# The kept part of a GRU state is made on VectorE instead of GpSimd, from the third graph on

### Which function is being tuned?

```python
x = x + gnn(layernorm(x), adj)
x = x + ffn(layernorm(x))

# gnn, A = (adj != 0)
for i in range(3):
    m = h @ weight[i]
    aggr = A^T m                      # per graph, 1024 x 1024
    gi = aggr @ w_ih.T + b_ih; gh = h @ w_hh.T + b_hh
    r = sigmoid(i_r + h_r); z = sigmoid(i_z + h_z)
    n = tanh(i_n + r * h_n)
    h = (1 - z) * n + z * h           # z * h is the "kept part"

# ffn: top 2 of 8 experts by gate scores
out = sum over chosen e of (gelu(x @ W1[e] + b1[e]) @ W2[e] + b2[e])
```

### What was edited?

From graph 2 on, GpSimd no longer calls `keep`, and VectorE issues the same multiplication itself, between the second step of the tanh's argument and what follows it. It signals the same semaphore. VectorE's wait for the turned input now stands for both halves of layer 0.

```diff
+        KEPT_FROM = 2
...
                     for c in range(2):
-                        keep(b, l, c)
+                        if b < KEPT_FROM:
+                            keep(b, l, c)
                         if b == LAST - 1 and l == 0 and c == 0:
                             scatter(b - 2, 2, 3)
...
                         nc.vector.tensor_tensor(rt[c][:, :], IN, rt[c][:, :], ALU.add).then_inc(t2_done, 1)
-                        if b == LAST:
+                        if b >= KEPT_FROM:
                             dve.wait_ge(z_done, n + 1)
-                            if l == 0 and c == 0:
+                            if l == 0:
                                 dve.wait_ge(prep_t, 4 * b + 4)
+                            if b == LAST and l == 0 and c == 0:
                                 for k in range(2):
                                     dve.wait_ge(y_stored[k], 16 * ((STRETCH[0][1] + 1 - k) // 2))
                             nc.vector.tensor_tensor(zh[c][:, :], zt[c][:, :], hidden(l, hT)[:, c, :], ALU.mult).then_inc(zh_done, 1)
```

### Where does the old version spend its time?

The page is one execution under the profiler, slowest core; times in us unless marked ns, Lnnn a source line. Parts: engine busy times, 40 slices in busy tenths (PEclk is TensorE's granted clock), DMA queues, the critical chain, the costliest instruction groups (busy, mean ns, idle before and its releaser), DMA issues.

```text
span 661.9 us, 12061 instructions
## 1 busy us (share of the span) xinstructions
PE 633.8 (96%) x3733; PEld 542.8 (82%) x3733; DVE 486.6 (74%) x1305; ACT 339.6 (51%) x728; POOL 339.3 (51%) x337
## 2 busy tenths in 40 slices
PE   8999999999999999999999998999999997999993
PEld 7787888777878878777886778999998777999993
DVE  5767787797698688779768886867764687984544
ACT  4436337337534733743663287666662336663440
POOL 2212322356636646654665832271723777777773
PEclk9999999999999999999999999999999999998998
DMA  9515613111511502231171116586541144653333
GB/s 323 182 40 160 223 64 113 79 52 49 207 44 56 215 16 88 103 129 48 47 217 34 56 41 216 147 236 202 172 134 48 53 116 129 183 153 85 94 91 107
DMA packets 71690, 78.61 MB, mean 119 GB/s; under 512 B 10174, under 2 KB 57676, under 8 KB 71628
## 3 DMA queue, kind: packets, MB, share of 16 engines
q1 hardware_dynamic: 63520, 62.69, 30.0%
q0 software_dynamic: 7168, 14.69, 7.6%
q10 hardware_dynamic: 940, 0.46, 0.3%
HBM read 56.71 MB, written 21.10 MB: 118 GB/s over the span
## 4 chain that ended last, share of the span: by engine, by line
PE 49%; POOL 17%; DVE 14%; issue 9%; ACT 6%; DMA 4%; POOLq 0%; DVEq 0%; SPq 0%
PE banks L1373 18%; POOL got L654 16%; PE banks L1366 13%; PE banks L1525 5%; PE banks L1495 5%; PE banks L1328 3%; DMA stage<-in_adj_dram 2%; PE banks L1349 2%; ACT xr L714 1%; ACT rt L783 1%; ACT rt L773 1%; DVE rt L1129 1%; DVE stats L883 1%; PE banks L1482 1%; DVE hT L1133 1%
## 5 line engine op out<-in xcount | busy, mean ns | idle before, releaser
L1366 PE MATMUL banks<-A,hN_hi 128*128 128x512 f32 x384 | 153.5, 400 | 0.8 <-issue 0.6
L1366 PE MATMUL banks<-A,hN_lo 128*128 128x512 f32 x384 | 150.2, 391 | 0.0
L635 POOL DMA_INDIRECT sorted_x<-xr,rows_now x112 | 117.1, 1046 | 54.1 <-issue 31.5
L654 POOL DMA_INDIRECT got<-sorted_y,slots x112 | 109.9, 981 | 55.9 <-issue 55.9
L622 POOL TENSOR_TENSOR zh<-zt,hT 128x512 f32<-128x512 f32 x42 | 54.8, 1304 | 156.1 <-ACT zt L775 156.0
L1366 PEld LDWEIGHTS banks<-A,hN_hi 128*128 128x128 f32 x384 | 72.1, 188 | 18.3 <-DVE hN_lo L1052 2.9
L761 ACT ACTIVATE ag_hi<-banks 128x512 fp32r<-128x512 f32 x48 | 28.6, 596 | 111.7 <-PE banks L1366 111.7
L1366 PEld LDWEIGHTS banks<-A,hN_lo 128*128 128x128 f32 x384 | 72.2, 188 | 14.2
L1495 PE MATMUL banks<-xT,w 128*128 128x128 f32 x512 | 63.0, 276 | 6.4 <-DVE w L1182 6.3
L1495 PEld LDWEIGHTS banks<-xT,w 128*128 128x128 f32 x512 | 59.7, 192 | 7.8 <-DVE w L1182 7.5
L1373 PE MATMUL banks<-ag_hi,wi_hi 128*128 128x512 f32 x144 | 59.0, 410 | 3.4 <-DVE ag_lo L1097 3.3
(11 more groups left out here) (187 smaller groups left out, 1270.1 us busy)
## 6 DMA issues: line engine op xcount, KB each, us to landing
stage<-in_adj_dram SPq DMA_DIRECT2D x64, 512.0 KB, 5.3
xg<-sorted_x SPq DMA_DIRECT2D x128, 64.0 KB
sorted_y<-yo SPq DMA_DIRECT2D x32, 256.0 KB
out_dram<-x SPq DMA_DIRECT2D x7, 512.0 KB, 3.2
sorted_x<-xr,rows_now POOLq DMA_INDIRECT x112
got<-sorted_y,slots POOLq DMA_INDIRECT x112
sorted_x<-zeros SPq DMA_DIRECT2D x18, 64.0 KB
w_raw<-in_L_ffn_W_dram SPq DMA_DIRECT2D x1, 1024.0 KB, 5.7
```

The source lines that it names most:

```text
L635: nc.gpsimd.indirect_dma_start(out=sorted_x[round_of(b)], out_offset=bass.IndirectOffsetOnAxis(ap=rows_now[:, t, k:k + 1].bitcast(U32), ax ...
L654: nc.gpsimd.indirect_dma_start(out=got[:, q % 2, t, j, :], out_offset=None, in_=sorted_y[r], in_offset=bass.IndirectOffsetOnAxis(ap=y_rows ...
L1366: ins = nc.tensor.matmul(AG[c], h[:, t, :], A[b % 2 if b < LAST else 0][:, t, CH * c:CH * c + CH], start=(t == 0 and h is hidden(l, hN_hi) ...
```

### How fast was the old version?

| | |
|---|---|
| time, median of 3 runs | 664.52 us (664.41 to 664.76) |
| profiled execution | 663.62 us, span 661.9 us |
| PE (TensorE matmuls) busy | 633.8 us, 96% |
| DVE (VectorE) busy | 486.6 us, 74% |
| ACT (ScalarE) busy | 339.6 us, 51% |
| POOL (GpSimd) busy | 339.3 us, 51% |
| chain that ended last | PE 49%, POOL 17%, DVE 14%, issue 9%, ACT 6%, DMA 4% |

### Faster or slower?

Run time stayed within half a per cent, up by 0.37%.

| | before | with the change |
|---|---|---|
| time, median of 7 runs each | 664.52 us (664.06 to 665.02) | 667.05 us (665.99 to 668.90) |
| ratio | | 1.0037, 95% interval 1.0027 to 1.0047 |
| profiled execution | 663.62 us, span 661.9 us | 668.90 us, span 667.1 us |
| DVE busy | 486.6 us | 510.5 us |
| POOL busy | 339.3 us | 299.5 us |

The change costs 2.5 us. TensorE does the same work and waits more. The two profiles lie further apart than the medians, 5.3 us: that of the kernel before is 0.9 us faster than its median, and that of the change, the slowest of its seven, 1.9 us slower.

What follows compares the result with a forecast made beforehand. TensorE, nearly always busy in graphs 0 to 6, was taken to bound the kernel. Graphs 2 to 5 lose 3.2 us, graph 6 returns some 1.2: net +2.0 us, 666.4 us, range 663.4 to 668.2.

Steps and rivals of the forecast that it cites:

- Delay of TensorE in a graph runs through to the end: Graphs 0 to 6: TensorE is nearly always busy, so the end moves by the sum of its delays.
- Layers 0 and 1, 0.2 us a graph and nothing: Layer 0 adds about 0.2 us, where half 1's turning comes late; in layer 1 idle or ScalarE's later normalisation hides the product.
- Layer 2, 0.6 us a graph: No idle before the step behind the tanh: about 0.6 us paid, through the scores into TensorE's wait at the next graph.
- The sum for graphs 2 to 5, 3.2 us: Four graphs, each paying 0.6 us in layer 2 and 0.2 us in layer 0: 3.2 us.
- Graph 6 gives back 1.2 us: VectorE's 1.45 us wait for GpSimd's product behind scatters goes, the product fitting within the tanh; some 1.2 us come back.
- Nobody waits for the scatters: GpSimd's scatters start earlier with the change, but nobody waits for them, so they give no gain.
- The way to the other side, relief from GpSimd's products: If GpSimd's products also slow VectorE's conversions and small chain steps in other graphs, kernel ends at 662.5 us; faster: 0.2.

### Why was the prediction right?

The prediction was 666.4 us, slower, for 2 us of delay in the graphs; the kernel took 667.05 us, 2.5 us more than before. **The main cause is the place of ten of the thirty products:** the one of half 1 in layers 0 and 1 stands on VectorE ahead of the low part of half 0 of the node-major state, for which TensorE is waiting. With all thirty products on VectorE but that low part made first, the kernel took 664.72 us, ratio 1.0006 (0.9993 to 1.0020), where the change has 1.0037 (1.0027 to 1.0047). The prediction did not have this wait; the direction was right, and that the size came close was partly luck.

- *Delay of TensorE in a graph runs through to the end: held.* In the profiled executions graphs 2 to 6 became 3.6 us longer, and none of it was made good behind them. Among the runs at a mean granted clock of 0.993 or more the kernel lost 3.0 us.
- *Layers 0 and 1, 0.2 us a graph and nothing: the sum was too small and the place wrong.* I looked at the step behind the tanh and took the late turning of half 1 for what TensorE would feel. It felt the low part, one row earlier on VectorE: before, that ended 0.27 us ahead of its matmul; with 0.60 us more in front, TensorE waited 0.23 us and fell back by 0.4 to 0.5 us, twice a graph, part of which waits further on gave back. With these ten products alone on VectorE graphs 2 to 5 grew by 1.8 us, 0.4 a graph. For the turned half 1 of layer 1 ScalarE was indeed the later one: VectorE still idled 0.77 us for it there (0.96 before).
- *Layer 2, 0.6 us a graph: mis-sized, it was 0.3.* TensorE's wait for the compared scores grew from 0.57 to 0.87 us. VectorE had idled 0.20 us there one step earlier, ahead of the low part of the turned input, and the product filled that first; I had only looked for idle directly ahead of the step behind the tanh. A product also adds only 0.60 to 0.61 us from start to start between operations that don't depend on each other, though its length is 0.68.
- *The sum for graphs 2 to 5, 3.2 us: near by two errors that cancel.* They grew by 4.27 us. Graphs 2 to 4 grew by 0.8 us each on average, the figure of the sum, though made of other parts. Graph 5 grew by 1.86, with a slip of 1.1 us on top, which came with a wait for a tile of the adjacency matrix (2.56 us where it had been 1.44). That wait was also longer with the low part first (2.31) and with the twenty products alone (1.90), and not with the ten (1.50). I have no experiment for it.
- *Graph 6 gives back 1.2 us: right in kind, the net was half.* About 1.4 us came back at its first half, but graph 6 pays for its own two low parts as well, which the sum left out: from the last state of graph 5 to that of graph 6 the kernel gained 0.6 us, and 1.4 us with the low part made first. With only graph 6 moved the time was 664.45 us, ratio 0.9999 (0.9988 to 1.0010), too small a gain to measure.
- *"Nobody waits for the scatters": held*, in the list of waits.
- *The way to the other side, relief from GpSimd's products: real, larger where both engines work, and already in the balance.* With the product made on both engines the kernel took 682.5 us, so VectorE's added work, put beside GpSimd's unchanged one, costs 18 us, and taking it from GpSimd gives 15.5 of them back. Before the change these collisions hardly happened: in graphs 2 to 6 only five operations of VectorE were held by a product, four conversions of the adjacency matrix (1.20 to 1.21 us for 0.69) and one step behind the tanh (1.14 for 0.69), 2.5 us in all. Small steps and conversions lost 2.2 us more, such as one of 0.41 us for 0.17 beside an indirect DMA of GpSimd. With the change both losses are gone, and no conversion took more than 0.69 us; how much of this reached TensorE was not measured apart. So the relief was not 15 us to be won from the kernel before, and the time did not end on that side.
- *What is left open: the clock behind the graphs.* The profiled execution of the change ran its first expert matmuls at a granted clock of 0.65, behind an idle of TensorE of 2.01 us (1.71 before). Of six profiled executions with 2.0 us or more of idle there, three ran those matmuls slower (2.77 to 3.63 us against 2.05), of two with 1.71 none. The longer idle comes with the product in layer 2 of graph 6. But at the expert matmuls behind graph 7, where all eight had the same idle of 2.30 us, two of the eight ran slower as well (3.51 and 3.68 us), and in one of them, that with the twenty products alone, this makes up the whole 1.3 us that its profiled execution lost. The times don't settle it either: kernels with that product in graph 6 spread by 2.8 to 3.9 us over twelve runs and the one with only ten products by 1.4, but the kernel before, without it, spread by 3.6 us over 29 runs. No run shows that the longer idle lowers the clock, and why it falls in some executions and not in others is open.

### What carries over to other kernels?

When work is put into an engine's order, look at what stands directly behind it, and who waits for that: here ten products, each 0.6 us ahead of an operand of TensorE, cost as much in graphs 2 to 5 as twenty others, and a swap of two independent operations gave back 2.3 us of 667. For each later consumer on the path, compare how long its input had been ready before with what is put in front, and charge this in every stage, also in the one where the change is to gain. Idle may be taken up one or two operations ahead of the one you look at. And where two variants differ by 1 us, compare runs of the same granted clock, and look for the place of the loss in the trace: of the twenty products' 1.3 us, only about 0.3 lay in the graphs.

### What did the runs show of the hardware?

In these traces VectorE operations with two operands in SBUF don't run beside a GpSimd product or subtraction of 128x200 and more; none that begins behind its start ends less than 0.55 us behind its end. GpSimd's operations of 128x8 elements held none of them. The first `hT` of layer 2 went from 0.69 to 2.88 us merely because it now begins 0.02 to 0.03 us behind the start of GpSimd's 2.4 us subtraction. Before, in graph 4, it began 0.26 us ahead of it and was untouched, and GpSimd's subtraction took 2.65 us. After, in graph 5:

```profile
344.40 2.36 POOL L616 TENSOR_TENSOR hN_lo<-xn,hN_hi 128x1024 fp32r<-128x1024 f32 x1 [13.12 <-ACT hN_hi L733]
344.42 2.88 DVE L1137 TENSOR_TENSOR hT<-zh,rt 128x512 f32<-128x512 f32 x1
```

It cost little there, for VectorE had had 2.7 us of idle behind it. The Trainium skill, GPSIMD Engine Reference, section Specifications, says that GpSimd shares its SBUF interfaces with VectorE, with contention for VectorE instructions in a 2-port mode or with two SBUF inputs. By that rule, the trace agrees: 0.68 became 1.21 us with two SBUF operands, and 0.69 stayed with a PSUM operand beside the same product. An operation with a single SBUF operand was held too, the conversion of the adjacency matrix from int32, which took 1.21 us beside GpSimd's product before the change; in which mode it ran, no view shows:

```profile
248.08 1.21 DVE L909 TENSOR_SCALAR A<-stage 128x1024 fp32r<-128x1024 int32 x1
```
